# The conv's base product on ScalarE, with a new order of calls, in a 16-layer selective-scan stage

## What was changed

The first product of each chunk moves from VectorE's taps to a new function on ScalarE, `base_taps`, with a semaphore of its own, and VectorE's taps wait for it. The lists of calls of GpSimd, ScalarE and VectorE get a new order; TensorE's list stays. The number of other instructions and their operands stay the same. The diff, without the list of semaphore names, which gains "based":

```diff
@@ -1305,7 +1305,7 @@
             BCR = 2 * ST
             UW = STATES_PER_UNIT * W
             UNITS = ST // STATES_PER_UNIT
-            TAP_ORDER = tuple((j, back) for back in range(4) for j in range(JC))
+            TAP_ORDER = tuple((j, back) for back in range(1, 4) for j in range(JC))
             TAPS = len(TAP_ORDER)
             FILLS = 2 * -(-UNITS // ROWS_PER_BANK)
             CONV_BANK, DT_BANK, ROW_RING, Y_BANK, DRIVE_RING, OUT_BANK = 0, 1, (2, 3), 4, (5, 6), 7
@@ -1499,21 +1499,28 @@
                     at = DR + 3 * BCR + k
                     return w_mid[:, slot(s), j, at:at + 1]
 
+                def base_taps(act, s):
+                    if not there(s):
+                        return
+                    act.wait_ge(sem["u_scaled"], s + 1)
+                    weights_there(act, s)
+                    if s:
+                        act.wait_ge(sem["split4"], s)
+                        act.wait_ge(sem["u_ready"], s)
+                    for j in range(JC):
+                        last = act.activation(conv(j), us[:, j, :], ACT.Identity, bias=conv_w(s, j, 4), scale=conv_w(s, j, 3))
+                    last.then_inc(sem["based"], 1)
+
                 def taps(dve, s):
                     if not there(s):
                         return
-                    if s:
-                        dve.wait_ge(sem["split4"], s)
-                    for i, (j, back) in enumerate(TAP_ORDER):
-                        if back:
+                    dve.wait_ge(sem["based"], s + 1)
+                    for j, back in TAP_ORDER:
+                        if back > 1:
                             dve.wait_ge(sem["tapped"], TAPS * s + TAP_ORDER.index((j, back - 1)) + 1)
-                            o = images(conv(j))[:, :, back:]
-                            dve.scalar_tensor_tensor(o, images(us[:, j, :])[:, :, :N - back], conv_w(s, j, 3 - back), o,
-                                                     ALU.mult, ALU.add).then_inc(sem["tapped"], 1)
-                        else:
-                            dve.wait_ge(sem["u_scaled"], s + 1)
-                            dve.tensor_scalar(conv(j), us[:, j, :], conv_w(s, j, 3), conv_w(s, j, 4), ALU.mult,
-                                              ALU.add).then_inc(sem["tapped"], 1)
+                        o = images(conv(j))[:, :, back:]
+                        dve.scalar_tensor_tensor(o, images(us[:, j, :])[:, :, :N - back], conv_w(s, j, 3 - back), o,
+                                                 ALU.mult, ALU.add).then_inc(sem["tapped"], 1)
 
                 def clip_u(dve, s):
                     if not there(s):
@@ -1859,18 +1866,18 @@
                         pool.memset(starts, 0.0)
                         pool.memset(low[:, :], 1.0).then_inc(sem["cleared"], 1)
                         for s in range(-2, STEPS):
+                            read_pool(pool, s + 1, 5)
+                            read_pool(pool, s + 1, 6)
                             read_pool(pool, s + 1, 7)
+                            exponents(pool, s + 2, 4)
+                            exponents(pool, s + 2, 5)
                             read_pool(pool, s + 2, 0)
-                            exponents(pool, s + 2, 4)
+                            exponents(pool, s + 2, 6)
+                            exponents(pool, s + 2, 7)
                             read_pool(pool, s + 2, 1)
-                            exponents(pool, s + 2, 5)
                             read_pool(pool, s + 2, 2)
                             read_pool(pool, s + 2, 3)
-                            exponents(pool, s + 2, 6)
                             read_pool(pool, s + 2, 4)
-                            read_pool(pool, s + 2, 5)
-                            exponents(pool, s + 2, 7)
-                            read_pool(pool, s + 2, 6)
 
                     @block.tensor
                     def _(pe):
@@ -1908,63 +1915,64 @@
                         act.preload_act_table_set(LOG_EXP_TABLES)
                         fold_norm(act, 0)
                         set_a(act, 0)
-                        for s in range(-1, STEPS + 1):
-                            fold_norm_next(act, s)
-                            unit_decays(act, s - 1, 5)
+                        for s in range(-2, STEPS):
+                            unit_decays(act, s, 4)
+                            unit_decays(act, s, 5)
+                            base_taps(act, s + 1)
+                            unit_decays(act, s, 6)
+                            fold_norm_next(act, s + 1)
                             set_a_next(act, s + 1)
-                            unit_decays(act, s - 1, 6)
-                            exp_u(act, s)
-                            exp_z(act, s)
-                            copy_low(act, s)
-                            exp_dt(act, s)
-                            unit_decays(act, s - 1, 7)
-                            copy_rows(act, s - 1, 2)
-                            decays(act, s, 0)
-                            decays(act, s, 1)
-                            copy_rows(act, s, 0)
-                            decays(act, s, 2)
-                            decays(act, s, 3)
-                            decays(act, s, 4)
-                            decays(act, s, 5)
-                            decays(act, s, 6)
-                            decays(act, s, 7)
-                            square(act, s + 1)
-                            copy_rows(act, s, 1)
-                            unit_decays(act, s, 4)
-                            root(act, s + 1)
+                            exp_u(act, s + 1)
+                            exp_z(act, s + 1)
+                            copy_low(act, s + 1)
+                            exp_dt(act, s + 1)
+                            unit_decays(act, s, 7)
+                            copy_rows(act, s, 2)
+                            decays(act, s + 1, 0)
+                            decays(act, s + 1, 1)
+                            copy_rows(act, s + 1, 0)
+                            decays(act, s + 1, 2)
+                            decays(act, s + 1, 3)
+                            decays(act, s + 1, 4)
+                            decays(act, s + 1, 5)
+                            decays(act, s + 1, 6)
+                            square(act, s + 2)
+                            copy_rows(act, s + 1, 1)
+                            decays(act, s + 1, 7)
+                            root(act, s + 2)
 
                     @block.vector
                     def _(dve):
                         for s in range(-1, STEPS + 1):
                             scan(dve, s - 1, 6)
+                            drive(dve, s - 1, 7)
                             split(dve, s)
                             series_dt(dve, s)
                             soften(dve, s)
                             scan(dve, s - 1, 7)
                             dt_u(dve, s)
+                            silu_z(dve, s)
                             drive(dve, s, 0)
                             drive(dve, s, 1)
                             scan(dve, s, 0)
                             gate(dve, s - 1)
+                            scan(dve, s, 1)
                             drive(dve, s, 2)
-                            scan(dve, s, 1)
+                            drive(dve, s, 3)
+                            add_out(dve, s - 1)
                             scan(dve, s, 2)
-                            add_out(dve, s - 1)
-                            drive(dve, s, 3)
                             drive(dve, s, 4)
                             scan(dve, s, 3)
+                            scale_x(dve, s + 1)
+                            scale_u(dve, s + 1)
                             scan(dve, s, 4)
-                            scale_u(dve, s + 1)
-                            scale_x(dve, s + 1)
                             taps(dve, s + 1)
                             clip_u(dve, s + 1)
+                            clip_z(dve, s + 1)
                             drive(dve, s, 5)
-                            clip_z(dve, s + 1)
+                            drive(dve, s, 6)
+                            silu_u(dve, s + 1)
                             scan(dve, s, 5)
-                            silu_u(dve, s + 1)
-                            drive(dve, s, 6)
-                            silu_z(dve, s + 1)
-                            drive(dve, s, 7)
 
             with ExitStack() as st:
                 fw = sb(st, "final_w", [CP, KC])
```

(2 more changed lines are left out.)

## The program it belongs to

```python
def causal_conv(u, w, b):
    uc = jnp.swapaxes(u, 1, 2)
    y = lax.conv_general_dilated(uc, w, (1,), [(K - 1, 0)], dimension_numbers=('NCH', 'OIH', 'NCH'), feature_group_count=I)
    return jnp.swapaxes(y + b[None, :, None], 1, 2)
...
    def step(h, inp):
        u_t, dt_t, B_t, C_t = inp
        dA = jnp.exp(dt_t[:, :, None] * A)
        h = dA * h + (dt_t * u_t)[:, :, None] * B_t[:, None, :]
        y = jnp.einsum('bin,bn->bi', h, C_t)
        return (h, y)
...
def mamba_layer(x, p):
    in_w, cw, cb, xp_w, dtw, dtb, a_log, dp, ow, nw = p
    h = rmsnorm(x, nw)
    xz = jnp.einsum('blh,ch->blc', h, in_w)
    u, z = jnp.split(xz, 2, axis=-1)
    u = jax.nn.silu(causal_conv(u, cw, cb))
    proj = jnp.einsum('bli,ci->blc', u, xp_w)
    dt_r, Bm, Cm = (proj[..., :R], proj[..., R:R + N], proj[..., R + N:])
    dt = jax.nn.softplus(jnp.einsum('blr,ir->bli', dt_r, dtw) + dtb)
    A = -jnp.exp(a_log)
    y = selective_scan(u, dt, A, Bm, Cm, dp)
    y = y * jax.nn.silu(z)
    return x + jnp.einsum('bli,hi->blh', y, ow)
```

## Where the time went without the edit

| what | value |
|---|---|
| time before, median of 3 runs | 942.72 us (941.81 to 943.29) |
| the profiled execution's own time | 939.89 us |
| its span | 938.1 us (cores 931.3 to 938.1) |
| TensorE busy | 756.2 us, 81% of the span |
| VectorE busy | 697.9 us, 74% |
| ScalarE busy | 553.7 us, 59% |
| GpSimd busy | 400.9 us, 43% |
| VectorE's nine taps a step (line 1511), 288 in all | 59.1 us, 282 ns each |
| VectorE's scans (line 1778), 256 in all | 261.0 us, 1040 ns each |

### One profiled run, no edit

The page is one execution under the profiler, slowest core; times in us unless marked ns, Lnnn a source line. Parts: engine busy times, 40 slices in busy tenths (PEclk is TensorE's granted clock), DMA queues, the critical chain, the costliest instruction groups (busy, mean ns, idle before and its releaser), DMA issues. The chain is left out here.

```text
span 938.1 us, 17513 instructions; the slowest of 8 cores (931.3 to 938.1 us)
## 1 busy us (share of the span) xinstructions
PE 756.2 (81%) x5642; PEld 646.5 (69%) x5642; DVE 697.9 (74%) x1709; ACT 553.7 (59%) x1722; POOL 400.9 (43%) x410
## 2 busy tenths in 40 slices
PE   4745876866859888888888898888888888888856
PEld 3644766755848777777777777777777777777745
DVE  2362322523037999999999999999999999999931
ACT  3142223123346777787777877778767787777721
POOL 1000000010005665666655666656666666556630
PEclk8856866765656999999999999999999999999985
DMA  8404203600000022020220201202012021000010
GB/s 183 98 1 118 71 3 89 182 1 0 1 1 1 1 62 62 1 61 2 62 62 1 61 10 53 62 2 61 25 38 62 1 63 38 24 2 1 1 37 5
DMA packets 17843, 37.70 MB, mean 40 GB/s; under 512 B 4471, under 2 KB 11920, under 8 KB 17528
## 3 DMA queue, kind: packets, MB, share of 16 engines
q1 hardware_dynamic: 17752, 36.59, 14.3%
HBM read 36.47 MB, written 0.11 MB: 39 GB/s over the span
## 5 line engine op out<-in xcount | busy, mean ns | idle before, releaser
L1765 POOL TENSOR_TENSOR m_hid<-m_hid,m_rows 128x432 f32<-128x432 f32 x256 | 280.8, 1102 | 249.8 <-DVE m_hid L1778 162.2
L1778 DVE TENSOR_TENSOR_SCAN m_hid<-m_decay,ps 128x432 f32<-128x432 f32 x256 | 261.0, 1040 | 2.0 <-ACT m_decay L1739 1.2
L1799 PE MATMUL ps<-m_hid,ident 128*128 128x216 f32 x1024 | 243.8, 366 | 2.3 <-POOL m_hid L1765 2.2
L1714 ACT ACTIVATE m_decay<-m_dt,m_a_neg 128x70 f32<-128x70 f32 x768 | 193.8, 340 | 8.7 <-DVE m_dt L1661 8.7
L1799 PEld LDWEIGHTS ps<-m_hid,ident 128*128 128x128 f32 x1024 | 175.7, 193 | 4.1 <-POOL m_hid L1765 3.8
L1756 DVE TENSOR_TENSOR ps<-m_dtu,ps 128x432 f32<-128x432 f32 x256 | 149.0, 605 | 4.4
L1727 POOL TENSOR_TENSOR m_exponent<-m_dt,m_a_neg 128x432 f32<-128x432 f32 x128 | 118.0, 922 | 0.0
L1686 PEld LDWEIGHTS ps<-m_parts,m_pick 96*128 96x128 bf16 x1024 | 50.4, 99 | 73.3 <-issue 70.4
L1686 PE MATMUL ps<-m_parts,m_pick 96*128 96x72 bf16 x1024 | 65.3, 197 | 41.6 <-ACT m_rows L1699 26.1
L1739 ACT ACTIVATE m_decay<-m_exponent 128x420 f32<-128x420 f32 x128 | 69.3, 542 | 32.2 <-POOL m_exponent L1727 32.2
L267 POOL MEMSET at_v<- 72x408 f32 x3 | 1.3, 435 | 145.3 <-POOLq L126 145.3
(11 more groups left out here) (282 smaller groups left out, 1205.0 us busy)
## 6 DMA issues: line engine op xcount, KB each, us to landing
m_w_in<-in_m_w_in SPq DMA_DIRECT2D x16, 576.0 KB
m_w_scan<-in_m_w_scan SPq DMA_DIRECT2D x16, 313.5 KB
m_w_mid<-in_m_w_mid SPq DMA_DIRECT2D x16, 223.5 KB
m_diag_d<-in_m_diag_d SPq DMA_DIRECT2D x16, 192.0 KB
moe_w<-in_moe_w SPq DMA_DIRECT2D x2, 1344.0 KB, 10.8
f_w<-in_f_w SPq DMA_DIRECT2D x4, 576.0 KB, 7.8
m_w_dt<-in_m_w_dt SPq DMA_DIRECT2D x16, 73.5 KB
f_w<-in_f_w SPq DMA_DIRECT2D x2, 384.0 KB
```

The lines of the kernel that those rows point to most:

```text
L1714: last = act.activation(images(decay[:, s % 2, n, j, :])[:, :, 1:], images(dt[:, s % 2, j, :])[:, :, 1:], ACT.Exp, scale=a_neg[:, slot(s), ...
L1765: pool.tensor_tensor(mine, mine, spread(rows[:, s % 2, unit, :]), ALU.mult).then_inc(sem["pool_read"], 1)
L1778: dve.tensor_tensor_scan(unit_of(hid, s, unit).rearrange("p n j t -> p (n j t)"), unit_of(decay, s, unit).rearrange("p n j t -> p (n j t)" ...
L1799: last = pe.matmul(ps[:, Y_BANK, :JW], ident[:, :], hid[:, s % 2, n, :, :].rearrange("p j t -> p (j t)"), start=False, stop=unit == SUM_OR ...
```

## Measured

New time over old: 0.993, so faster.

The changed kernel took 935.33 us (median of four, 934.8 to 936.95) against 942.26 us of the kernel before on the same chip: a ratio of 0.993, 95% interval 0.9912 to 0.9947. That is 7 us faster; 23 us were forecast. The time lies outside the range given. Of the four runs of the new order with the products on VectorE (see the experiments), one was slow on one die (970.96 us), so that kernel's time and ratio are those of its three fast runs.

The account below looks back on a forecast made before the run. VectorE's own queue was taken to set the 19.32 us step of the last stage. Of 0.77 us leaving it, 0.7 to 0.75 us were kept over 32 steps, 23 us in all, giving 919.5 us, range 914 to 931.

Parts of the forecast that it names:

- term for losses: New VectorE waits, late exp of u and the gap filled by z's product, together set at zero to 0.2 us a step.
- VectorE's queue sets the step, so what leaves it counts: Last stage: VectorE is busy 18.97 of 19.32 us a step; work leaving its queue counts unless a new wait replaces it.
- The products hold 0.77 us, 24.6 us over the stage: VectorE's queue, last stage: the three products in front of the taps hold it 0.77 us a step, 24.6 us over 32.
- A product on ScalarE takes 0.25 us: ScalarE gains three instructions of about 72 elements, 0.25 us each, 0.75 us a step, and has room for them.
- One scan hides the products, to within 0.1 us: VectorE's wait for "based": one scan of about 1 us covers ScalarE's products, which end within 0.1 us of its end.
- The fold of the norm weights may make the exp of u some tenths late in every second step: ScalarE: products in front of the exp of u cost nothing, except some tenths where folding the norm weights comes before it.
- Moving z's product fills a gap of 0.13 us: VectorE's queue: z's product placed behind dt times u may fill a gap of 0.13 us.
- The way to the other side: Tight places of the new order each stall VectorE 0.3 to 0.4 us, 1.1 us a step, giving 953 us; slower 0.04.

## Looking back

### Why the prediction was wrong

The main cause of the small gain: moving the products took 0.77 us out of VectorE's queue in each of 32 steps, and the new order filled 0.22 us more, but new waits of 0.04 to 0.27 us at five places, 0.71 us a step together, came into the same queue. The step of the prediction that failed is its term for losses: it put them at zero to 0.2 us a step and kept 0.7 to 0.75 us, where 0.71 us were lost and 0.19 us kept. The largest loss, 0.27 us, is the wait of the first tap for ScalarE's products, and comes from a mis-sized price: 0.75 us for the three products, which took 1.09 us. With that wait alone taken away (the products without the bias operand, so that the convolution's bias is left out) the kernel took 926.4 us, 0.985 of the kernel before; with the wait of the output sum alone taken away (output projection in front of the skip term) 930.5 us, 0.989; with both 921.5 us, 0.979. The changed kernel took 935.3 us, 0.993.

- **VectorE's queue sets the step, so what leaves it counts.** Right. Four kernels in which a known amount entered or left the queue had the step that this gives at full clock: 19.59 us with the products moved in the old order (19.6 expected), 19.59 with the new order alone (19.6, in its steps at full clock), 18.87 without the bias operand (18.86) and 18.99 with the output projection first (18.98).
- **The products hold 0.77 us, 24.6 us over the stage.** Right: with the new order and the products put back, they hold 0.75 us from start to start.
- **A product on ScalarE takes 0.25 us.** This term was mis-sized, and the largest loss comes from it. It was read from the decays, 18 in 4.48 us, which have a scale from memory but no bias. The products have both, and have 0.345 us from start to start and 0.40 us each: three took 1.09 us, and without the bias (with the function Copy for Identity) 0.82 us. The Trainium skill, in "ScalarE: Activation LUTs" under "What ACT_TABLE_LOAD costs", states 186 ns plus 0.833 ns an element, about 93 ns more for each pointer operand, and an overlap of about 93 ns between neighbours. By that page, as an estimate, 72 elements with two such operands give 0.34 us from start to start and with one 0.25 us. The trace agrees with both. A single product it makes 0.43 us, where the trace has 0.40.
- **One scan hides the products, to within 0.1 us, and all losses are zero to 0.2 us a step.** Wrong, and this is where the forecast went. The round trip was 1.53 us from the start of scaled u, and the queue covered 0.30 + 0.96 = 1.26 us of it. The products began 0.03 us after u was scaled, not 0.25 us as forecast, which gave back 0.2 us of what their length cost. A scan lasts 1.04 us but lets the next instruction start after 0.96 us, so it covers less than its duration. The forecast worked out this one place; the output sum (0.15 us), the drive that waits for the scan right in front of it (0.12 us), and u with the series (0.17 us), 0.44 us together, were put at nothing in the sum without a count.
- **The fold of the norm weights may make the exp of u some tenths late in every second step.** Right in kind and smaller: u came 0.12 us late there and 0.04 us in the other kind of step, and both kinds lasted 19.13 to 19.14 us. The wait of 1.67 us for u before was room only in part: in such a step the fold (1.75 us) and the making of A (0.41 us), which before stood in the other kind of step, now stand in it behind the products.
- **Moving z's product fills a gap of 0.13 us.** Right, and larger: 0.49 us from start to start behind dt times u became 0.27.
- **The way to the other side** named two of the places that did cost, the products behind unit 5's decay and the output sum behind two scans and three drives. It priced them at 0.3 to 0.4 us each, where they cost 0.27 and 0.15, and it stood outside the sum. For the first it had the wrong reason: unit 5's decay was over at 582.98 us, before scaled u was done at 583.01, and it is the products' own length that VectorE waits for. The root behind a later decay cost nothing that can be seen.
- **Each half alone would not have been faster.** With the products moved in the old order the kernel took 949.7 us; with the new order alone 963.8 us, where the kernel before took 940.7 us beside them. Of these 23 us, the step at full clock explains 32 times 0.27, about 9 us. The rest comes with steps in which TensorE's granted clock falls to half. On the core of the profile the stage took 630.2 us, 25 us more than before: 19 us in nine such steps of 2.1 us more each, 8 us from the 0.27 us in each of 29 steps, less 2 us, by which the first two steps and a few uneven ones were shorter. The gain needs both halves.

What stays open: the waits of unit 4's drive, of u and of the series were not taken away by a run. And whether the taps of a chunk could start behind their own product was not tried. The three chunks share one PSUM bank, and ScalarE would still be writing it. The Trainium skill, in "PSUM — Partial Sum Buffer" under "PSUM bank collisions raise a hardware error", says that two engines on one bank and quadrant at once raise an error and lose data; no run here shows it.

### What to carry to other kernels

When one engine's in-order queue sets the time and a piece of it is moved elsewhere, list every round trip of the new order: its latency against the queue's work between its ends, counted from start to start, and add up what is not covered. Price a moved instruction by one with the same operands: with a bias from memory a product took about 0.1 us more here, and three of them a third of what the move had saved. Waits of 0.1 to 0.2 us hardly appear in a list of idle time, because they vanish in the overlap of neighbours; compare starts with those of a kernel that lacks the wait.

### What the runs showed of the hardware

- An instruction on VectorE that waits for the one right in front of it starts 1.07 to 1.08 us after a scan's start, one that does not wait 0.96 us: about 0.12 us for a dependence inside one queue. The softplus series shows the same on shorter instructions: before the change the last of three (dt) started 0.42 us after the start of its predecessor of 0.38 us, whose result it reads, and the scan behind it, which does not read it, 0.30 us after the start of dt, which also lasts 0.38 us. This is read from the traces and was not isolated.
- TensorE's clock is a second price of an order of calls. With the new order and the products on VectorE, TensorE stood still for 1.77 us in a step, worked again, and about 2 us later the granted clock fell to 0.50 for six microseconds, which cost 2.16 us in that step; the eight matmuls on a zero tile took 3.25 us there and 1.73 us in the changed kernel. The changed kernel, with a pause of 1.30 us at that place, kept 1.00 through the stage. But nine of 29 steps had the fall and all had the pause, so the pause alone does not decide it. The Trainium skill, in "TensorE: Matmul & The Clock Gate" under "What's actually happening", says that the low level is the default and activity lifts it; the trace agrees in that the fall came behind a pause.
